# Four turned-maxima rows copied in one go, two rotated halves moved, and two score maxima moved ahead: a fused transformer block on eight cores

### Which function is being tuned?

```python
# x (8, 512, 512), cond (8, 512)
x = rmsnorm(x) * (1 + scale) + shift            # scale, shift from quantised cond @ w_proj
nx = ada_rmsnorm(x, cond, w_norm1, t1_...)
q, k, v = nx @ wq + bq, nx @ wk + bk, nx @ wv + bv   # 16 heads of 32
q = q * cos + rotate_half(q) * sin
k = k * cos + rotate_half(k) * sin
scores = einsum('bshd,bthd->bhst', q, k) / sqrt(32)
probs = softmax(scores, axis=-1)
x = x + einsum('bhst,bthd->bshd', probs, v) @ wo + bo
nx = ada_rmsnorm(x, cond, w_norm2, t2_...)      # t2: two layers of the condition
x = x + gelu(nx @ w_gate) * (nx @ w_up) @ w_down
```

### What was edited?

ScalarE copies all four first rows in one go ahead of the first exponential, where before two of them stood behind the first and the second exponential. `rope_high(2)` moves ahead of `v_high(0)` and `t2_rows(0)`; `rope_high(3)` moves from ahead of block 0 to behind its `v_high(3)`. TensorE computes the first two maxima units of head 4 ahead of `mt` 0, and VectorE reads them after `silu(1)`; the maxima left over are dealt to the blocks anew, 46 in place of 48.

```diff
--- before.py
+++ after.py
@@ -32,7 +32,6 @@
 BANKS = 5
 DEN = 5
 PARTS = [(0, 0), (0, 1), (1, 0)]
-INIT = 4
 EARLY = 2
 
 
@@ -80,9 +79,9 @@
 
 
 AFTER_QK = [("v", 0, 0), ("max", 0, 0), ("v", 0, 1), ("max", 0, 1), ("max", 1, 0), ("t2", 0), ("max", 1, 1), ("v", 1, 0), ("max", 2, 0), ("v", 1, 1),
-            ("max", 2, 1), ("max", 3, 0), ("v", 2, 0), ("max", 3, 1), ("t2", 1), ("v", 2, 1), ("mt", 0), ("v", 3, 0), ("v", 3, 1)]
+            ("max", 2, 1), ("max", 3, 0), ("v", 2, 0), ("max", 3, 1), ("t2", 1), ("v", 2, 1), ("max", 4, 0), ("mt", 0), ("v", 3, 0), ("v", 3, 1)]
 PV_TURN = [0, 2, 2, 2, 2, 2, 2, 2, 2, 2, 2, 2, 2, 2, 2, 2]
-MAX_COUNT = [7, 7, 6, 6, 6, 6, 2, 5, 3]
+MAX_COUNT = [6, 6, 7, 6, 5, 6, 2, 4, 4]
 SUM_TURNS = [(0, 0), (0, 1), (1, 0), (1, 1), (2, 0), (2, 1), (3, 0)]
 SUM_STEP = {2: (0, 0), 4: (0, 1), 6: (1, 0), 8: (1, 1), 11: (2, 0), 14: (2, 1), 15: (3, 0)}
 MT_STEP = {1: 2, 2: 5, 3: 9}
@@ -118,7 +117,7 @@
 def block_max(b, t):
 
     counts = MAX_COUNT[b] if b < len(MAX_COUNT) else 0
-    first = INIT * TT + sum(MAX_COUNT[:b])
+    first = sum(use[0] == "max" for use in AFTER_QK) * 2 + sum(MAX_COUNT[:b])
     units = [divmod(first + i, TT) for i in range(counts)]
     return units[t * counts // TT:(t + 1) * counts // TT]
 
@@ -863,9 +862,9 @@
                 rope_bias(n + 1, 1)
             rope_bias(3, 0)
             rope_bias(3, 1)
+            rope_high(2)
             v_high(0)
             t2_rows(0)
-            rope_high(2)
             act.wait_ge(emb_step, 8)
             act.wait_ge(normed, KT)
             residual_bias(0)
@@ -891,9 +890,8 @@
                     act.wait_ge(rows_set, HT)
                     act.sem_inc(bank_free[k], 1)
 
-            first_row(0)
-            first_row(1)
-            rope_high(3)
+            for j in range(HT):
+                first_row(j)
 
             def exponentials(h, k):
 
@@ -929,10 +927,9 @@
                     if b > 3:
                         act.wait_ge(sum_done, HT * ((b - 3) // 2) + j + 1)
                     exponentials(h, k)
-                    if b == 0 and j < 2:
-                        first_row(j + 2)
                 if b == 0:
                     v_high(3)
+                    rope_high(3)
                 if b in OUT_STEP:
                     output_high(OUT_STEP[b])
                 if b == 8:
@@ -1204,7 +1201,7 @@
                 nc.vector.tensor_tensor(y[:, 1, at], bank[k][:, 0:KT], vec("t2_b2")[:, at], ALU.add).then_inc(bank_free[k], 1)
 
             for kind, *which in AFTER_QK:
-                if kind == "max":
+                if kind == "max" and which[0] < HT:
                     for t in range(2):
                         head_max(which[0], 2 * which[1] + t)
                 if (kind, *which) == ("t2", 1):
@@ -1214,6 +1211,10 @@
                     dve.wait_ge(z_set, 2)
                     dve.sem_inc(bank_free[k], 1)
             silu(1)
+            for kind, *which in AFTER_QK:
+                if kind == "max" and which[0] == HT:
+                    for t in range(2):
+                        head_max(which[0], 2 * which[1] + t)
 
             def invert_sums(g, part):
 
```

### Where does the old version spend its time?

How to read it: one execution, slowest core, us unless ns; L and a number is a source line. 1 busy time by engine, 2 the same in 40 slices (tenths; PEclk the granted TensorE clock), 3 DMA queues, 4 the chain that set the end, 5 groups by cost and what they waited for, 6 DMA issues and landing times.

```text
span 295.1 us, 3784 instructions; the slowest of 8 cores (291.3 to 295.1 us)
## 1 busy us (share of the span) xinstructions
PE 261.8 (89%) x1376; PEld 112.6 (38%) x1376; DVE 171.6 (58%) x269; ACT 134.4 (46%) x206; POOL 59.1 (20%) x67
## 2 busy tenths in 40 slices
PE   0156959999969999989998999999999999999995
PEld 0126443443422323222234443444444444444442
DVE  0265687996828888858386699852535261621113
ACT  1441666343475556697677427622425251511110
POOL 1001010003973457679600010000000000000000
PEclk9999957989997999999999899989999999999999
DMA  6999999450337039200041050764000000000003
GB/s 100 310 348 330 351 330 248 126 142 14 108 88 234 1 96 290 78 19 2 1 170 45 2 213 0 243 212 187 0 2 0 0 1 2 0 1 2 0 0 142
DMA packets 8130, 32.75 MB, mean 111 GB/s; under 512 B 1168, under 2 KB 4752, under 8 KB 6032
## 3 DMA queue, kind: packets, MB, share of 16 engines
q1 hardware_dynamic: 7536, 31.98, 34.5%
q10 hardware_dynamic: 576, 0.52, 0.7%
HBM read 27.92 MB, written 1.05 MB: 98 GB/s over the span
## 4 chain that ended last, share of the span: by engine, by line
PE 61%; DVE 8%; issue 3%; POOL 3%; ACT 3%; ACTq 0%; POOLq 0%; DVEq 0%
PE pair L747 14%; PE ring L485 13%; PE pair L485 12%; PE ring L613 4%; PE pair L584 4%; PE pair L636 4%; PE pair L582 3%; PE pair L621 3%; DVE mx L1184 2%; PE pair L704 1%; DVE attn_area L1246 1%; PE ring L704 1%; ACT qhl L902 1%; PE pair L500 1%; DVE x2T L1376 1%
## 5 line engine op out<-in xcount | busy, mean ns | idle before, releaser
L1184 DVE TENSOR_REDUCE mx<-pair 128x1 f32<-128x512 f32 x64 | 40.0, 682 | 13.2 <-PE pair L582 13.1
L747 PE MATMUL pair<-hT,attn_area 128*128 128x512 f16 x192 | 44.2, 383 | 0.0
L485 PE MATMUL pair<-nx,attn_area 128*128 128x512 f16 x168 | 38.5, 385 | 1.2 <-DVE nx L1120 0.7
L485 PE MATMUL ring<-nx,attn_area 128*128 128x512 f16 x168 | 37.4, 379 | 0.0
L747 PEld LDWEIGHTS pair<-hT,attn_area 128*128 128x128 f16 x192 | 18.9, 99 | 23.0 <-issue 1.7
L902 ACT ACTIVATE probs<-pair 128x512 f32<-128x512 f32 x40 | 22.1, 602 | 11.2 <-PE pair L584 8.3
L485 PE MATMUL ring<-nx,wqkvo 128*128 128x512 f16 x96 | 24.3, 420 | 2.6 <-DVE nx L1120 2.5
L987 ACT CAST hT<-qb 128x512 f16<-128x512 f32 x16 | 9.9, 618 | 32.9 <-DVE qb L1352 32.2
L485 PEld LDWEIGHTS pair<-nx,attn_area 128*128 128x128 f16 x168 | 16.3, 99 | 22.5 <-issue 2.8
L485 PEld LDWEIGHTS ring<-nx,attn_area 128*128 128x128 f16 x168 | 16.5, 98 | 19.8
L582 PE MATMUL pair<-attn_area 96*128 96x512 f16 x64 | 21.0, 390 | 2.1 <-ACTq L892 1.9
(11 more groups left out here) (167 smaller groups left out, 378.4 us busy)
## 6 DMA issues: line engine op xcount, KB each, us to landing
mods_w<-in_gud SPq DMA_DIRECT2D x4, 1536.0 KB, 8.7
mods_w<-in_t SPq DMA_DIRECT2D x1, 3072.0 KB, 16.2
stage<-in_gud SPq DMA_DIRECT2D x2, 1536.0 KB, 7.8
probs<-in_gud SPq DMA_DIRECT2D x2, 1536.0 KB, 8.5
attn_area<-qhl SPq DMA_DIRECT2D x20, 128.0 KB, 2.6
probs<-in_w_proj SPq DMA_DIRECT2D x4, 512.0 KB, 10.4
mods_w<-in_t SPq DMA_DIRECT2D x1, 2048.0 KB, 19.2
attn_area<-in_wqkvo SPq DMA_DIRECT2D x2, 1024.0 KB, 23.8
```

The source lines that it names most:

```text
L485: mm = nc.tensor.matmul(ps, lhs(p, k), rhs(q, k), start=(k == 0 and p + q == 0), stop=(k == KT - 1 and (p, q) == PARTS[-1]))
L747: mm = nc.tensor.matmul(bank[m], wdn[:, f // GF % 4, p, f % GF, m * P:(m + 1) * P], hT[:, q, f % 3, :], start=(f == 0 and p + q == 0), sto ...
L1184: nc.vector.tensor_reduce(mx[:, h, t:t + 1], bank[n], AX_X, ALU.max).then_inc(bank_free[n], 1)
```

### What were the times without the change?

| what | us |
|---|---|
| measured, three runs | 310.35, 294.28, 310.5 (median 310.35) |
| the profiled execution's own time | 296.88 |
| its span, slowest core / range of the cores | 295.1 / 291.3 to 295.1 |
| TensorE busy (x1376) | 261.8 (89%) |
| VectorE busy (x269) | 171.6 (58%) |
| ScalarE busy (x206) | 134.4 (46%) |
| GpSimd busy (x67) | 59.1 (20%) |
| mean granted TensorE clock, by core | 0.958 to 0.968 |

### Faster or slower?

New time over old: 0.9904, so faster.

The changed kernel is faster by about 1%: the ratio of its time to the time before is 0.9904, with a 95% interval of 0.9878 to 0.9929. That is 2.8 us (0.0096 x 295.1 us, the median of the undisturbed runs before), or 2.1 to 3.6 us by the interval; the medians of the undisturbed runs are 295.11 us before and 291.92 us after. In three of the twelve runs of each kernel the time was 310 to 311 us, in the changed kernel because two cores of one die ran at a mean granted clock of 0.88 to 0.89, and these runs are left out.

What follows compares the result with a forecast made beforehand. TensorE was taken to be held by other engines where the change acts, and mostly to bound blocks 1 to 15. 0.7 + 1.9 + 0.5 = 3.1 us, counted as 2.8 from 294.28: 291.5 us, between 289.5 and 294.6.

Steps and rivals of the forecast that it cites:

- The wait for GpSimd ahead of the turned maxima: Ahead of the turned maxima: third high part copied at once and two head 4 maxima filling the pause save about 0.7 us.
- The pause on the bank: Block 0: with four rows copied together the bank is free before the block starts, so TensorE's 1.91 us idle goes.
- One maximum fewer in block 0, the slow spell and the burden of the fourth high part: Block 0: one maximum fewer and less slow spell, partly taken back by ScalarE's fourth high part, about 0.5 us together.
- Nearly all of it should stay: Blocks 1 to 15, mostly bound by TensorE, should keep nearly all of the 3.1 us; 2.8 us counted.
- The rival that the prediction named, a late stack of the fourth pair: Block 2: late stacking DMAs make TensorE and VectorE wait over 3 us, clock drops, end at 295.5 us; no separate chance.

### Why was the prediction right, and where its steps were off?

**The main cause of the measured outcome is the bank of the turned maxima.** Before, this PSUM bank was released only after ScalarE's fourth row copy, which stood behind two exponentials, and TensorE waited 1.91 us for it in block 0, on most cores with its clock falling behind the pause. The kernel before with nothing but the four copies put together measured a ratio of 0.9887 (0.9856 to 0.9918) to the kernel before. Its stretch from the first score maximum to the output projection was 78.9 to 79.0 us, against 81.8 to 82.0 us before (on the six cores that ran at the full clock when the scores began). The whole change measured 0.9904 (0.9878 to 0.9929) and 77.8 us. The copies alone thus give a gain in time that is not measurably smaller than that of the whole change, and 2.9 of the 4.0 us in the stretch. The prediction named this pause as its largest term.

The time does not show it the other way round. With two of the four copies put back behind exponentials in the changed kernel, the stretch rose by 2.0 to 2.4 us, but the ratio was 0.9907 (0.9879 to 0.9936), as with the whole change. These are the kernels side by side. The mean core is the mean span of all cores in all undisturbed executions; the time goes by the slowest core and is about 1.8 us more than its span. A spell is one at the lower clock level at the first gate and up products:

| kernel | stretch, us | ratio of times | mean core, us | cores with the spell, of 8 |
|---|---|---|---|---|
| before | 81.8 to 82.0 | 1 | 291.2 and 291.5 | 2 |
| before, with the four copies together | 78.9 to 79.0 | 0.9887 | 288.3 | 1 |
| the whole change | 77.8 to 77.9, one core 80.6 | 0.9904 | 288.5 | 7 |
| changed, two copies put back | 79.8 to 80.2 | 0.9907 | 289.6 | 4 |
| changed, third high part put back | 78.6 to 78.8, one core 79.5 | 0.9901 | 288.1 | 3 |
| changed, fourth high part put back | 77.7 | 0.9878 | 287.9 | 7 |
| changed, old deal of the maxima | 78.6 to 78.7 | 0.9876 | 287.9 | 3 |

By the mean core, two copies put back cost 1.1 us. That fits the profiled executions: the stretch is 1.8 us longer on the mean of the eight cores, and three cores fewer have the spell behind it (3/8 of 1.7 us is 0.6 us), which leaves 1.2 us. By the same measure the four copies alone give all that the whole change gives. No other single part shows a gain in time: with any one of them undone, neither the ratio nor the mean core is higher than with the whole change.

**The forecast of 2.8 us off the time was met (0.0096 x 295.1 = 2.8 us), but by two errors that cancel.** It summed 3.1 us in the stretch and let nearly all of it stay. The stretch gave 4.0 us, and over 1 us of that was lost outside of it or by the one late core. The absolute 291.5 us started from a run of 294.28 us, 0.8 us under the median before, and met a median of 291.92 us.

**Step by step:**

- The wait for GpSimd ahead of the turned maxima was forecast at 0.7 us. With the third high part put back behind ScalarE's copies for `v` and t2, the turned maxima started 0.8 us later, after 0.76 us of waiting for GpSimd, and the stretch was 0.8 us longer. Right for the stretch; the time did not show it.
- The pause on the bank was forecast at 1.9 us. With two of the four rows put back behind exponentials, it came back at 1.90 to 1.91 us on every core, and the stretch was 2.0 us longer, 2.4 us where the clock fell too. Right.
- One maximum fewer in block 0, the slow spell and the burden of the fourth high part were forecast at 0.5 us together. This term was too small. The deal of the maxima alone is worth 0.8 us (78.6 us of stretch with the old deal, against 77.8). The spell in block 0 made one t2 round take up to 1.94 us in place of 1.06. In the changed kernel with two copies put back it cost some 0.4 us by the output projection (80.2 against 79.8 us, cores with and without it). In the kernel before it was dearer by an estimate of ours: cores 0 and 1 had no spell there and took 81.2 us, of which 0.7 us came from their granted clock of 0.81 at the start of the scores, so a core with neither would take 80.5 us, and the spell made that 81.8. It would follow that the copies alone saved some 1.6 us of pause (what was left of its 1.91 us was 0.37 us on an exponential) and 1.3 us of spell. The place of the fourth part costs or gives nothing over the stretch: 77.7 us with it ahead of block 0.
- "Nearly all of it should stay" failed. Behind the output projection TensorE waits 0.98 us for VectorE in every kernel here, and on some cores the granted clock then falls to its lower level: after the change six matmuls took 1.9 to 2.7 us in place of 1.47, and the rest of the kernel ended 1.7 us later (143.2 against 141.45 us from the output projection to the end). That happened on seven of eight cores after the change and on two of eight before. In the kernel with the four copies alone it happened on one of eight, which would explain how a stretch 1.1 us longer could give a time that is not longer.
- The rival that the prediction named, a late stack of the fourth pair, took place on one core of eight. GpSimd stood idle 4.58 us for the fourth high part, the stacking DMAs went out 3.9 us later than before, counted from the first score maximum, one issue of theirs took 1852 ns in place of 583, TensorE stood 1.38 us in block 2, its clock fell, and the stretch of that core was 80.6 us in place of 77.8. The other seven waited 0.16 to 0.28 us there. With the fourth high part put back ahead of block 0, five cores had an issue of 1.59 to 2.06 us, and all eight took 77.7 us. The rival's price of 2.8 us for a core was near what the prediction gave (over 3 us), but it does not hit every core, so the time stayed below 295 us.

**The clock levels.** In the spells of this account the profile's granted clock falls from 1.00 to 0.50 for a few microseconds (as on core 0 of the changed kernel between 155 and 158 us), and one round of eight float32 matmuls takes 1.06 us at the one level and 1.93 us at the other, or something between where the level changes within it. The Trainium skill, "TensorE: Matmul & The Clock Gate", in its section "Part 1: The HAM clock gate", names 1.2 GHz and 2.4 GHz as the two states of the clock gate; the two durations agree with that. They are not all that the traces show: the profiled execution before also had stretches at 0.81, on cores 0 and 1 up to 73 us and on all cores at about 190 us, and no other profiled execution had any.

**What stays open.** Why the spell at the gate and up products hits seven of eight cores where the stretch is 77.7 or 77.8 us, and four of eight or fewer where it is longer, was not settled. The pause ahead of it is 0.98 us in all of them. The counts are from one profiled execution of each kernel, but the mean granted clocks of all undisturbed executions point the same way: it was 0.981 or more on 10 of 72 cores with the whole change, on 16 of 32 with the four copies alone and on 20 of 32 with the old deal. That this spell is where the rest of the gain went is argued from these numbers and not shown; no kernel was run that removes the 0.98 us. What makes one issue or one transfer slow stays open as well.

### What carries over to other kernels?

Where banks are handed out in one fixed order, look for a bank whose last reader stands behind other work on its engine: two small copies moved ahead of the exponentials gave 2.9 us in the stretch here, while the pause that the profile showed was 1.91 us; the rest is, by the estimate above, the clock that fell behind it. When work is put off to unburden an engine, follow what it feeds: the fourth high part, put off, gained nothing and left the DMAs behind it 0.2 us short of time, so that one slow issue cost a core 2.8 us. And the gain of one stretch is not the gain of the time: measure both, per core, and compare the granted clock of what comes behind.

### What did the runs show of the hardware?

- TensorE's granted clock fell behind pauses as short as 0.98 us, 1.38 us and 1.9 us, but not each time: with the same 1.90 us pause four cores fell (the t2 round took 1.73 to 1.94 us) and four did not (1.06 us). Ahead of the pause of 0.98 us stand 48 matmuls of one column each (1.34 us), so the pause was not all of the light work there.
- A DMA issue on SyncE's queue mostly takes 0.55 to 0.64 us, and now and then much longer, in the same order on the queue as on the other cores. Of the 48 stacking issues of the fourth pair on eight cores one took 1.85 us in the changed kernel and five took 1.59 to 2.06 us with the fourth high part ahead of block 0; over all eight kernels it was 12 of 384 (0.99 to 2.29 us). It cost a core time only where TensorE already waited for the last of them.
- One transfer of turned maxima took 6.3 us from issue to landing on one core and 2.4 us on another, in the same program, and held TensorE for 2.10 us.
- In one profiled execution of the kernel before, the granted clock stood at 0.81 from 190 to 203 us on cores 0 to 3, with TensorE busy throughout. On cores 0 and 1 it stood there also from 60 to 72 us, where cores 2 and 3 of the same die kept 1.00.
- The same program on eight cores differs by 2.8 us in the time of its first score product (66.4 to 69.2 us), and the time of the run is that of the core where this and a late DMA or a slow spell add up.
